# Clears of the slot table and the accumulators issued behind the row stores

## The diff under test

The call of clear moves from ahead of the eight row stores to behind them. The clears, their sizes, their order and all waits are the same.

```diff
                 y_t = yslot[P:YROWS, :].rearrange("(e p) c -> p e c", p=P)
-                clear()
                 for c in range(HALF):
                     sp.wait_ge(xn_ready, c + 1)
                     sp.wait_ge(weights_ready, c + 1)
                     sp.dma_start(xtab_t[:, 2 * c:2 * c + 2, :], rows[:, 2 * c:2 * c + 2, 0:C + E]).then_inc(row_stored, 16)
+                clear()
                 with sp.Fori(0, NG // 2) as i:
                     for u in range(2):
                         sp.wait_ge(ya_ready, 2 * i + u + 1)
```

## The computation

```python
x = x + 0.5 * _L0_ffn_ref(_layernorm(x), ...)
x = x + _L0_attn_ref(_layernorm(x), ...)
x = x + 0.5 * _L0_ffn_ref(_layernorm(x), ...)

def _L0_ffn_ref(x, w_gate, w_shared_up, w_shared_down, w_up, w_down):
    ...
    shared = jax.nn.silu(g_s) * y_s @ w_shared_down
    scores = jax.nn.sigmoid(x_flat @ w_gate)
    _, topk_idx = jax.lax.top_k(scores, TOPK)
    ...
    x_disp = jnp.zeros((E, CAP, C), x.dtype).at[flat_e, pos].set(x_flat[token_ids], mode='drop')
    up = jnp.einsum('ecd,edh->ech', x_disp, w_up)
    g_r, v_r = jnp.split(up, 2, axis=-1)
    h_r = jax.nn.silu(g_r) * v_r
    out_r = jnp.einsum('ech,ehd->ecd', h_r, w_down)
    y_ts = out_r[flat_e, pos_c]
    ...
    routed = (y_ts.reshape(N, TOPK, C) * w[:, :, None]).sum(axis=1)
    return (shared + routed).reshape(B, T, C)
```

## Where the time went without the edit

| | |
|---|---|
| median of 3 runs | 816.36 us (816.0 to 824.91) |
| profiled execution | 817.8 us, span 816.1 us |
| busy, share of the span | PE 70%, PEld 52%, DVE 52%, ACT 38%, POOL 53% |
| plain DMA queue (q1) | 68544 packets, 81.22 MB, 35.9% of 16 engines |
| GpSimd's DMA queue (q0) | 21504 packets, 47.26 MB, 24.6% |
| in the chain that ended last | SPq L318 4%, SPq L323 3%, POOL xg L500 3% |

### Its profile

One profiled execution on the slowest core, in us unless ns is written; L12 is line 12 of the kernel. 1 busy time (PEld: TensorE's weight loads), 2 busy tenths in 40 slices (PEclk: granted clock), 3 DMA queues, 4 the chain that ended last, 5 costly groups with the idle time before them and its releaser, 6 DMA issues.

```text
span 816.1 us, 12022 instructions
## 1 busy us (share of the span) xinstructions
PE 567.3 (70%) x3747; PEld 428.2 (52%) x3747; DVE 425.0 (52%) x1257; ACT 310.0 (38%) x724; POOL 435.0 (53%) x447
## 2 busy tenths in 40 slices
PE   4676499994135497989889897998952498876300
PEld 3564288893024365565647474666531297765200
DVE  6877124442333658587868787766752043332016
ACT  3366224442012354655646473756420143222000
POOL 5000466641583754546867764445077348888820
PEclk9676659998565799999999999999985699998555
DMA  9999547763244463536383836254033578986679
GB/s 344 357 314 369 194 131 209 219 203 122 71 116 97 101 138 78 118 70 141 116 173 111 176 116 120 88 121 119 18 124 145 166 187 167 167 135 71 71 204 336
DMA packets 90090, 128.98 MB, mean 158 GB/s; under 512 B 9472, under 2 KB 77888, under 8 KB 89664
## 3 DMA queue, kind: packets, MB, share of 16 engines
q1 hardware_dynamic: 68544, 81.22, 35.9%
q0 software_dynamic: 21504, 47.26, 24.6%
HBM read 65.31 MB, written 63.13 MB: 157 GB/s over the span
## 4 chain that ended last, share of the span: by engine, by line
PE 29%; POOL 19%; DVE 15%; issue 13%; DMA 11%; SPq 9%; ACT 2%; POOLq 0%; ACTq 0%; DVEq 0%
PE bank L1635 7%; POOL acc L543 6%; POOL table L478 5%; SPq L318 4%; PE bank L1442 3%; POOL comb L512 3%; SPq L323 3%; POOL xg L500 3%; PE bank L1504 3%; PE bank L1491 3%; PE bank L1425 3%; DMA xdT<-acc 2%; PE bank L1588 2%; DMA comb<-yslot,slot 2%; PE bank L1481 2%
## 5 line engine op out<-in xcount | busy, mean ns | idle before, releaser
L747 ACT ACTIVATE Pr<-bank,negmax 128x128 f32<-128x128 f32 (+1 forms) x256 | 90.6, 422 | 166.7 <-DVE negmax L1088 166.6
L543 POOL DMA_INDIRECT acc<-ysb,IDX x64 | 99.6, 1556 | 40.9 <-ACT ysb L714 22.6
L512 POOL DMA_INDIRECT comb<-yslot,slot x96 | 91.7, 955 | 51.3 <-issue 27.8
L500 POOL DMA_INDIRECT xg<-xtab,IDX x64 | 60.8, 950 | 93.3 <-DMA xtab<-rows 68.9
L478 POOL DMA_INDIRECT table<-xg,slot x84 | 83.8, 998 | 48.0 <-issue 24.1
L1442 PE MATMUL bank<-wdn,comb 128*128 (+1 forms) x256 | 73.6, 438 | 25.3 <-DVE ysb L1034 23.8
L1491 PE MATMUL bank<-ident,Pr 128*128 128x128 f32 x384 | 60.3, 281 | 31.0 <-ACT Pr L747 30.8
L1088 DVE TENSOR_REDUCE negmax<-bank 128x2 f32<-128x512 f32 (+1 forms) x96 | 65.8, 686 | 22.5 <-PE bank L1484 21.5
L1442 PEld LDWEIGHTS bank<-wdn,comb 128*128 128x128 f32 x256 | 52.7, 217 | 35.1 <-issue 25.8
L1635 PE MATMUL bank<-mems,sigma 128*128 128x512 f32 x128 | 65.8, 639 | 2.0 <-ACT V L774 2.0
L1491 PEld LDWEIGHTS bank<-ident,Pr 128*128 128x128 f32 x384 | 46.2, 146 | 38.1 <-ACT Pr L747 36.2
(11 more groups left out here) (251 smaller groups left out, 1135.6 us busy)
## 6 DMA issues: line engine op xcount, KB each, us to landing
table<-zrow SPq DMA_DIRECT2D x8, 1284.0 KB, 17.1
xg<-table SPq DMA_DIRECT2D x16, 642.0 KB, 4.5
yslot<-ysb SPq DMA_DIRECT2D x16, 512.0 KB, 3.6
acc<-zrow SPq DMA_DIRECT2D x12, 512.0 KB, 7.2
thirds<-part SPq DMA_DIRECT2D x48, 128.0 KB, 2.0
rows<-thirds SPq DMA_DIRECT2D x48, 128.0 KB
wup<-w_up SPq DMA_DIRECT2D x1, 4096.0 KB, 17.1
ysb<-thirds SPq DMA_DIRECT2D x24, 128.0 KB
```

Source lines behind the costliest of these rows:

```text
L500: g.indirect_dma_start(out=xg[gi % 2][:, e, 0:C + E], out_offset=None, in_=xtab[:, :], in_offset=bass.IndirectOffsetOnAxis(IDX[:, n:n + 1] ...
L512: g.indirect_dma_start(out=comb[:, t, k, :], out_offset=None, in_=yslot[:, :], in_offset=bass.IndirectOffsetOnAxis(slot[:, 2 * b + t, k:k ...
L543: g.indirect_dma_start(out=acc[e][:, :], out_offset=bass.IndirectOffsetOnAxis(IDX[:, n:n + 1], 0), in_=ysb[gi % 2][:, e, :], in_offset=Non ...
L747: last = a.activation(Pr[n % 2][:, w * i:w * i + w], bank[n % 2][:, w * i:w * i + w], ACT.Exp, bias=negmax[n % 2][:, i:i + 1])
```

## Forecast, written ahead of the run

The prediction took the experts' third copy to be bound by the first result store, behind all clears in SyncE's order on full DMA. 9.5 us there and perhaps 2 us more made about 11: 816.4 + 11 = 827 us, range 814 to 838.

## Measured

New time over old: 1.0209, so slower.

| | before | after |
|---|---|---|
| median | 818.59 us (4 runs, 816.0 to 824.91) | 836.76 us (4 runs, 833.35 to 840.28) |
| ratio, 95% interval | | 1.0209, [1.0163, 1.0256] |
| profiled execution, span | 817.8 us, 816.1 us | 835.7 us, 833.9 us |
| plain DMA queue (q1) | 81.22 MB, 35.9% | 81.22 MB, 34.8% |
| GpSimd's DMA queue (q0) | 47.26 MB, 24.6% | 47.26 MB, 23.7% |

The change made the kernel about 17 us slower (0.0209 of 816.4 us). The bytes are the same; they moved at another time.

A forecast was written before the change was run, and what follows sets the result against it.

The forecast's parts named there:

- The gain is small, since the indices and not the rows end the gathers' wait: First FFN's routing: gathers wait for the indices cast at 88.10 us, so they start at about 88.5 us, 2.2 us earlier.
- The stores wait behind the clears, and the third copy is what stops: First FFN's experts: SyncE issues result stores after all clears; with two result buffers, the third copy needs the first store landed.
- 50 us of clears and 12 us of gathers from 78 us on, so the clears land near 140 us: DMA beside the experts: about 50 us of full DMA for clears plus 20 gathers of 1.25 us, ending near 140 us.
- The first store lands 2 us behind the last clear, at 142 us: Experts' first result store: queued behind clears landing near 140 us, it lands at about 142 us.
- 9.5 us for the third copy: Experts' third copy into a result buffer: from 132.56 us to about 142 us, 9.5 us lost, replacing the 2.2 us gained.
- 2 us for slower gathers and a lower clock: Experts: gathers slower beside full queues and a clock falling while PE waits may add 2 us.
- Nothing is given back later, everything behind moves: After the experts: their end moves by about 11 us with everything behind; clears were needed much later, so nothing returns.
- The other way, with clears that run faster when nothing is beside them: Clears beside the experts: faster clears leave gathers and first stores untouched; only the 2.2 us gain remains, 814 us.
- The total and the chances: Whole kernel: 827 us; chances 0.01 faster by over 2%, 0.71 within 2%, 0.28 slower by over 2%.

## Afterwards

### Why the prediction had the mechanism and missed the size

The main cause of the measured slowdown (ratio 1.0209, about 17 us) is that the stores of the experts' results stand behind all clears in SyncE's issue order. SyncE was issuing clears until 142 us. The first result had been ready at 126.6 us, but its store landed only at 148.5 us. Both result buffers were occupied till then, and the copy of the third group's results waited (VectorE 12.1 us, ScalarE 13.3 us): it moved from 132.56 to 148.62 us and everything behind it with it. With the stores of the first six groups issued between the clears, on the same queue and with the same bytes, the wait vanished and the time from the first gather to the last copy of results fell from 121.9 to 110.3 us, against 102.4 us in the kernel before. So of 19.5 us in that stretch 11.6 are the order's. The execution took 828.5 us, ratio 1.0135 [1.0082, 1.0189] in place of 1.0209 [1.0163, 1.0256]. With a free DMA and only the first store held back by tiny stores in front of it, the same wait came up (9.5 us) and the kernel took 827.8 us.

The second cost is what is left with the wait gone, 7.9 us in that stretch. It goes with the clears taking DMA time from the gathers and stores: the DMA share was 1.06 from 140 to 160 us, and the gathers' median landing 5.3 us against 3.1. In the changed kernel most of it was covered, since the third copy was set by the store and not by the gathers.

Step by step:

- **The gain is small, since the indices and not the rows end the gathers' wait.** Right. The first gather waited for the index table (88.23 us) and started at 88.75 us, 1.95 us earlier than before; 2.2 us was said. In the second traces of both kernels it was 0.36 us (91.12 against 91.48), as routing itself ended at different times. It brought nothing: the third copy waited for the store.
- **The stores wait behind the clears, and the third copy is what stops.** Right, in place and in kind: the wait before the third copy is for the landing of a result store.
- **50 us of clears and 12 us of gathers from 78 us on, so the clears land near 140 us.** This is the step that failed, in its size. The last clear landed at 147.2 us, 70 us after the first was issued at 77.2. Part of the miss was there to be read in the kernel before. The sum took the clears to be over when their last issue was, at 79.2 us, but the last of them landed at 83.1 us. The gathers were under-counted, 20 against 32 issued from 78 to 145 us, yet cost little more than was said. In that stretch GpSimd's queue took 21.5% of the 16 DMA engines, 14.4 us, and the plain queue 84.9%, 56.9 us, nearly all of it clears (the shares sum to 1.06, so they weigh the queues and aren't elapsed time). So the larger miss is in the 50 us. How much of it is clears slowed by the gathers beside them stays open.
- **The first store lands 2 us behind the last clear, at 142 us.** The distance held and the instant missed: the store landed 1.4 us behind the last clear in both traces of the changed kernel, but at 148.5 us. It had been issued at 142.4 us, when the last clear was issued but not landed, and took 6.1 us to land, against 3.6 us as the median of the kernel before.
- **9.5 us for the third copy.** Mis-sized for that reason: it measured 16.1 us, and 20.7 us in the second pair of traces.
- **2 us for slower gathers and a lower clock.** The gathers' slowing is larger, about 5.5 us up to the first copy (36.7 against 31.3 us, means of two traces each), but it lies ahead of the stall and is absorbed by it. Behind the third copy the changed kernel lost nothing (62.1 and 60.9 us to the last copy, against 62.0 and 60.9), so this term added 0.1 us and not 2.
- **Nothing is given back later, everything behind moves.** Right. Experts' end moved by 16.1 us, the first adding of the second FFN by 17.0 us, the span by 17.8 us.
- **The other way, with clears that run faster when nothing is beside them.** It didn't come about: the issue of the clears took 64.8 us in place of 57.4, and gathers and stores ran beside them.
- **The total and the chances.** 827 us was forecast, and 0.71 was put on a change within 2%. With 16.1 us instead of 9.5 in the one term the sum gives 816.4 + 16.1 + 2 = 834.5 us; that it comes so near the traced 835.7 us is in part luck, as the 2 us weren't found where they were put. The measured ratio, 1.0209, lies just above the 2%, though its interval reaches down to 1.0163.

On the shared DMA, the changed kernel with the result stores moved to ScalarE's queue bears on a rule. Its third copy came without a wait for a store, but the clears beside it kept the DMA at 1.05 to 1.08 and the gathers' median landing at 4.9 us (3.1 us in the kernel before). The Trainium skill, "DMA: Bandwidth & Descriptors", section "Issuing engines are not separate DMA queues", says that DMAs run on the same 16 engines whoever issues them, and that issuing from several engines only saves the sequencer's time, which it calls usually small beside the DMA itself. The trace agrees as to the sharing; here the time saved wasn't an issue of 0.38 us, but the wait of 12 to 13 us behind SyncE's long row of clears. The same page, section "Queues, rings and completion order", says that each DMA engine takes turns between the queues. The gathers' 4.9 us beside table clears that took 17.5 us in their own queue fit that, though no run here shows the turns themselves.

What stays open: with only the accumulators' clears behind the row stores, the experts' stage took 103.7 us, against 103.9 and 100.9 in the two traces of the kernel before, yet the kernel took 826.6 us, ratio 1.0103 [1.0048, 1.0158]. Its attention was 6 us longer than in the first trace of the unchanged kernel (473.7 against 467.7 us), but a second trace of the unchanged kernel had 473.3 us too, with the same slow batch (granted clock 0.91 instead of 1.00, 4 us). Against that second trace its span is 3.9 us longer, 2.75 of them in the experts' stage. By the intervals chance alone doesn't cover the ratio, since ten more runs of the unchanged kernel gave 1.0018 [0.9984, 1.0053], and one trace doesn't show where the rest comes from. Nor is it settled whether routing ends later (the indices at 88 to 91 us) for a reason or by chance.

### What to carry to other kernels

On a queue that issues in program order, price a block of bulk DMAs by what stands behind it: find the first transfer behind that somebody needs, when its data is ready, and when the block has landed. Take the block's end from its last landing, not from the end of its last issue: the last clear landed 5.2 to 6.3 us after its issue began, and the needed store 1.4 us behind it. Here the delay cost nothing as long as one of the two result buffers was free; once both were full, every further microsecond of delay was lost. Work with a stall in it hides other costs, so taking the stall away gives back less than its length: of 19.5 us lost up to the last copy, 11.6 came back, and 7.9 us of slower gathers and stores came to light.

### What the runs showed of the hardware

- The issue of a clear was held up once some were under way: 0.46 us for the first table clear of 1284 KB in the changed kernel, 3.75 to 8.74 us from the fourth on. That the queue was full then is inferred from these lengths.
- Over the two long stretches compared, the DMA moved no more with more kinds of work: 343 GB/s with clears and few others (22 to 78 us, before), 342 GB/s with clears, gathers and stores (78 to 145 us, after). The clears took 57.4 us to issue there, and 64.8 us here.
- A store issued while clears were still landing took 6.1 us to land (3.6 us as the median of the kernel before), 1.4 us behind the last clear.
- 24 stores of 16 KB, each waited for, took 46.85 us: 1.95 us for issue, landing and wait.
- Unchanged code is not one time: 815.86 to 827.04 us over two chips (medians 816.64 us on one, 821.79 us on the other), with the attention 467.7 or 473.3 us long in two traces, one batch of it at a granted clock of 1.00 or 0.91.
